# A shorter lead of the row-maximum stream in a two-layer attention kernel

## Chip, cores and metric

The kernel runs on one core of one Trainium2 chip. The metric is the device time of one execution in microseconds; lower is better. Engines are named as in the profile: PE is TensorE, DVE is VectorE, ACT is ScalarE, POOL is GpSimd, SP is SyncE, which issues all DMAs here.

## The reference

Two attention layers follow one another on 8 images of 256 channels and 32 x 32 pixels (1024 positions). Each layer does, per image:

```python
xn  = group_norm(x, 32 groups) * gamma + beta
qkv = einsum('bchw,oc->bohw', xn, w_qkv) + b_qkv      # 3 * 256 rows, split over 8 heads of 32 channels
m   = softmax(einsum('bhcs,bhct->bhst', q * scale, k * scale), axis=-1)
a   = einsum('bhst,bhct->bhcs', m, v)
out = x + einsum('bchw,oc->bohw', a, w_proj) + b_proj
```

All of it is fp32. The softmax needs, for each of 8 heads and 1024 queries of an image, the maximum over 1024 keys.

## The kernel before

**Tiling.** There are 16 blocks (2 layers x 8 images), and a block is two *slots*, one for each half of the heads (4 heads): 32 slots, numbered n. Slot n has block j = n // 2 and half g; even slots have g = 0, odd ones g = 1. A slot is 64 *units* u. Unit u does for TensorE, in this order, one `scores_t` (L390; the transposed scores of 128 keys by 512 queries that ScalarE turns into exponentials), at some units a piece of dense work, and one `scores_for_max` (L415), which computes scores a second time, queries along the partitions, so that VectorE can take maxima over keys (L702). Every eighth unit (u = 3, 11, ...) ends with `weighted_values` (L436), and units 11 and 43 have the sums of the softmax (L450), whose reciprocal VectorE works out in `divide`.

**The maxima run ahead.** Unit u of the slot runs `scores_for_max` for max unit w = `AHEAD` + u, which from w = 64 on belongs to the next slot. Eight max units (`MAX_GROUP`) make one *max row* e of the slot, 0 to 7: head e % 4 of query half e // 4. Max row e is complete when unit 8e + 7 - `AHEAD` has been reduced; VectorE then reduces once more and negates (L710), and SyncE copies the result with four DMAs of 128 elements from `neg_max` into an extra row of `qs` (`load_row`, L294). That row is subtracted in `scores_t` by the matmul itself. `scores_t` waits for it at the first unit of each head and half, u = 32 * (e // 4) + e % 4.

**SyncE's order** is written out by hand. It runs through a slot in eight passes, u = 0, 8, ..., 56; pass k does, in order and with the waits standing in the queue:

- k < 4: `stage_head(k)`: six DMAs that bring head k of the next slot's q and k from `stage_*` into `qs` and `ks` (L284). The one of k = 0 waits for `qkl_done`, VectorE's last split of q and k, at unit 3.
- `slot_row`: `load_row` of max row `row_at(0, u + ROWS_AT)`, which waits for `neg_done`.
- odd slots: in pass 0 the load of a block (L257, L258), in pass 1 that of the residual (L266, L268).
- even slots from 2 on, k < 4: `store_piece(k)` (L274), which waits for VectorE's residual add `project_out` (L769) of unit 10 + 8k.

The prologue computes the first `AHEAD` max units of slot 0 before its first `scores_t`. Three PSUM banks rotate under each kind of scores, so `scores_for_max` waits for the maximum of three units before.

Of the kernel before, what the change touches and what calls it, by code (L numbers as in the profile page):

```python
# [38 lines left out]
HG = HEADS // CT  # L39
# [13 lines left out]
ROW_DMAS = 16 * (NT // NH)  # L53
RING = 3
MAX_GROUP = HG * NH
LEAD = 8
AHEAD = NT * HG + LEAD

LATER = 1
# [1 line left out]
PV_TILES = 2  # L61
DENSE_AT = (6, 9)
SUMS_AT = 11
ROWS_AT = 7
STATS_AT = (23, 26, 28, 33)
GN_AT = 51
NORMALISE_AT = (13, 17, 25, 29)
# [85 lines left out]
def attention_layers(nc, x, w_qkv, w_proj, pars, bias_v, bias_proj, ident_in, group_in, out):  # L153
    nc.disable_value_cache = True
    ctx = ExitStack()
    with ctx:
# [96 lines left out]
        def _(sp):  # L253
# [23 lines left out]
            def stage_head(n, b, h):  # L277


                if h == 0:  # L280
                    sp.wait_ge(qkl_done, 4 * n + 4)
                for dst, parts in ((ks[b], ("kh", "kl", "kh")), (qs[b], ("qh", "qh", "ql"))):
                    for r, part in enumerate(parts):
                        sp.dma_start(dst[HD * r:HD * (r + 1), h, :].bitcast(F32),  # L284
                                     stage[part][HD * h:HD * (h + 1), :].bitcast(F32)).then_inc(staged[h], 16)

            def load_row(row, b, e):

                hf, h = e // HG, e % HG

                sp.wait_ge(neg_done, row + 1)
                for t in range(NT // NH):
                    c = hf * HALF + t * P
                    sp.dma_start(qs[b][MROW:MROW + 1, h, c:c + P].bitcast(F32), neg_max[:, h, t:t + 1].bitcast(F32),  # L294
                                 allow_slow_non_contiguous=True).then_inc(row_loaded[h], 16)

            def slot_row(s, u, has_next=True):
                e = row_at(0, u)
                if e < NT:
                    load_row(row_at(s.n, u), s.qk, e)  # L300
                elif has_next:
                    load_row(row_at(s.n, u), 1 - s.qk, e - NT)
# [8 lines left out]
            sp.dma_start(wp[:, :, :], w_proj[0]).then_inc(wproj_loaded, 16)  # L311
            for h in range(HG):
                stage_head(0, 0, h)
            for e in range(AHEAD // MAX_GROUP):
                load_row(e, 0, e)

            def slot(s, next_layer=None, dsrc=None, ddst=None, done_layer=None, has_next=True):
# [3 lines left out]
                for u in range(0, UNITS, MAX_GROUP):  # L321
                    if has_next and u < HG * MAX_GROUP:
                        stage_head(s.n + 1, 1 - s.qk, u // MAX_GROUP)
                    slot_row(s, u + ROWS_AT, has_next)
                    piece = u // MAX_GROUP
# [617 lines left out]
```

## Time and profile before

| | us |
|---|---|
| median of 3 runs | 2150.2 (2148.45 to 2152.59) |
| the profiled execution | 2148.45 |
| its span, first to last instruction | 2146.7 |
| TensorE matmul busy | 2088.2 (97%) |
| GpSimd busy | 1790.8 (83%) |
| VectorE busy | 1697.4 (79%) |
| ScalarE busy | 1239.3 (58%) |
| granted TensorE clock, mean of full speed | 0.99 |

Busy times are those of instructions; waits don't count. An engine's queue is in order: an instruction that waits holds back everything behind it on that engine. Times in the rows below are microseconds from the start of the span. SPq is SyncE's queue of DMA instructions: the second column of such a row is how long it took SyncE to issue them, and the landing comes later.

### The profile page before, as it was taken

To read this page: it belongs to the slowest core of one execution; us is meant where nothing else is said; L and a number is where in the kernel's file an instruction comes from. 1 tells how busy PE (TensorE), PEld (TensorE's weight loads), DVE (VectorE), ACT (ScalarE), POOL (GpSimd) and SP (SyncE) were. 2 spreads that over 40 slices of the span, in tenths; PEclk is the share of its full clock that TensorE was granted. 3 is DMA by queue.
4 is the path that set the end of the run, shared out by engine and by line. 5 is a ranking of instruction groups with operands and counts; after the bars stand their busy time and mean duration, and the time that the engine had idled before them with its cause. 6 is when DMAs were issued, how large, how long until landed. Compare 5 with 4: busy or idle time off the path is not lost.

```text
span 2146.7 us, 41842 instructions
## 1 busy us (share of the span) xinstructions
PE 2088.2 (97%) x10552; PEld 1148.7 (54%) x10552; DVE 1697.4 (79%) x2896; ACT 1239.3 (58%) x2321; POOL 1790.8 (83%) x567
## 2 busy tenths in 40 slices
PE   5999999999999999999999999999999999999997
PEld 3455555555555555555655555555555555555542
DVE  3888888788888888788887888878887788888871
ACT  2456656565565655656565565655656556565554
POOL 2498888898887988888987888978988888888895
PEclk8999999999999999999999999999999999999999
DMA  4332233422234332244422334322343222433210
GB/s 125 60 84 51 55 90 80 101 55 68 62 75 101 75 81 53 52 100 99 99 51 51 85 80 100 75 53 63 71 99 80 75 53 55 99 80 80 55 35 31
DMA packets 208771, 157.53 MB, mean 73 GB/s; under 512 B 166528, under 2 KB 166784, under 8 KB 208512
## 3 DMA queue, kind: packets, MB, share of 16 engines
q1 hardware_dynamic: 208512, 154.48, 31.6%
q8 instruction: 114, 1.87, 0.4%
q14 instruction: 145, 1.19, 0.2%
HBM read 36.39 MB, written 16.78 MB: 25 GB/s over the span
## 4 chain that ended last, share of the span: by engine, by line
PE 92%; POOL 4%; issue 1%; DVE 1%; ACT 1%; SPq 1%; DMA 0%; ACTq 0%; POOLq 0%; DVEq 0%
PE ps_t L390 24%; PE ps_m L415 21%; PE ps_v L436 21%; PE ps_d L458 10%; PE ps_m L450 6%; PE ps_d L473 5%; PE ps_d L466 5%; POOL acc L870 3%; DVE raw_max L702 1%; SPq L284 1%; ACT pt L625 1%; PE ps_m L458 0%; PE ps_t L481 0%; DMA par<-pars_dram 0%; ACT xn L657 0%
## 5 line engine op out<-in xcount | busy, mean ns | idle before, releaser
L625 ACT ACTIVATE pt<-ps_t 128x512 f32<-128x512 f32 x2048 | 1110.4, 599 | 836.7 <-PE ps_t L390 825.1
L702 DVE TENSOR_REDUCE raw_max<-ps_m 128x1 f32<-128x512 f32 x2048 | 1317.3, 685 | 303.5 <-PE ps_m L415 278.8
L870 POOL TENSOR_TENSOR acc<-acc,pt 128x2048 f32<-128x2048 f32 x317 | 1450.7, 4576 | 33.0 <-POOL gn_c L855 5.5
L415 PE MATMUL ps_m<-ks,qs 96*128 96x512 f32 x2048 | 991.4, 485 | 9.2 <-DVE raw_max L702 7.9
L390 PE MATMUL ps_t<-qs,ks 97*128 97x512 f32 x2048 | 844.0, 413 | 22.5 <-issue 16.0
L390 PEld LDWEIGHTS ps_t<-qs,ks 97*128 97x128 f32 x2048 | 390.0, 191 | 389.3 <-issue 178.6
L870 POOL TENSOR_TENSOR acc<-pt 128x2048 f32<-128x2048 f32 x64 | 292.5, 4570 | 263.1 <-ACT pt L625 263.1
L436 PE MATMUL ps_v<-pt,v 128*32 128x512 f32 x4096 | 492.0, 598 | 0.0
L415 PEld LDWEIGHTS ps_m<-ks,qs 96*128 96x128 f32 x2048 | 390.9, 191 | 185.0 <-DVE raw_max L702 106.9
L458 PE MATMUL ps_d<-xn,wq 128*128 128x512 f32 x500 | 262.6, 608 | 5.8 <-ACT xn L657 5.8
L436 PEld LDWEIGHTS ps_v<-pt,v 128*32 128x32 f32 x4096 | 113.6, 109 | 258.7 <-issue 189.6
L473 PE MATMUL ps_d<-att,wp 128*128 128x512 f32 x256 | 132.4, 599 | 3.6 <-DVE att L758 2.8
L466 PE MATMUL ps_d<-wq,xn 128*128 128x256 f32 x488 | 125.1, 378 | 0.0
L458 PEld LDWEIGHTS ps_d<-xn,wq 128*128 128x128 f32 x500 | 97.9, 196 | 30.6 <-issue 10.4
L466 PEld LDWEIGHTS ps_d<-wq,xn 128*128 128x128 f32 x488 | 92.3, 189 | 17.6 <-issue 0.5
L747 DVE STREAM_TRANSPOSE turned<-ps_m 128x512 f32<-128x512 f32 x64 | 45.9, 717 | 38.3 <-PE ps_m L450 37.6
L710 DVE TENSOR_REDUCE neg_max<-raw_max 128x4 fp32r<-128x8 f32 x256 | 41.3, 161 | 41.3 <-DVE raw_max L702 40.2
L450 PE MATMUL ps_m<-pt,ones 128*32 128x512 f32 x536 | 71.6, 610 | 0.2 <-DVE raw_max L702 0.2
L450 PE MATMUL ps_m<-acc,ones 128*32 128x512 f32 x512 | 67.6, 599 | 0.0
L719 DVE SCALAR_TENSOR_TENSOR stage_ql<-ps_d,par,stage_qh 128x512 fp32r<-128x512 f32 x63 | 47.3, 751 | 21.0 <-ACT stage_qh L644 15.3
L473 PEld LDWEIGHTS ps_d<-att,wp 128*128 128x128 f32 x256 | 49.1, 193 | 18.2 <-issue 5.3
L769 DVE SCALAR_TENSOR_TENSOR res<-ps_d,bp,res 128x512 f32<-128x512 f32 x64 | 47.5, 743 | 14.0 <-PE ps_d L473 14.0
(49 smaller groups left out, 534.8 us busy)
## 6 DMA issues: line engine op xcount, KB each, us to landing
ks<-stage_kh SPq DMA_DIRECT2D x256, 128.0 KB, 2.4
qs<-stage_qh SPq DMA_DIRECT2D x256, 128.0 KB, 2.4
ks<-stage_kl SPq DMA_DIRECT2D x128, 128.0 KB, 2.4
qs<-stage_ql SPq DMA_DIRECT2D x128, 128.0 KB, 2.4
qs<-neg_max SPq DMA_DIRECT2D x1024, 0.5 KB, 2.0
xn<-x_dram SPq DMA_DIRECT2D x16, 512.0 KB, 4.2
res<-x_dram SPq DMA_DIRECT2D x16, 512.0 KB, 4.3
between<-res SPq DMA_DIRECT2D x32, 256.0 KB, 2.3
```

What stands on the lines that cost most here:

```text
L390: pe.matmul(ps_t[score_bank(s.g, u)][:, :], ks[s.qk][0:KROWS + 1, h, t * P:(t + 1) * P], qs[s.qk][0:KROWS + 1, h, hf * HALF:(hf + 1) * HAL ...
L415: pe.matmul(ps_m[max_bank(u)][:, :], qs[b][0:KROWS, h, c:c + P], ks[b][0:KROWS, h, kf * HALF:(kf + 1) * HALF], start=True, stop=True).then ...
L436: mm = pe.matmul(ps_v[HD * h:HD * (h + 1), :], v[s.v][:, t, c:c + HD], pt[t % 4][:, h, :], start=(t == 0), stop=(t == NT - 1))
L450: mm = pe.matmul(ps_m[bank][HD * h:HD * (h + 1), :], ones[:, :], tile[:, h, :], start=(k == 0), stop=(k == len(tiles) - 1))
L458: mm = pe.matmul(bank[:, :], wq[:, kt, c:c + P], xn[parity][:, kt, hf * HALF:(hf + 1) * HALF], start=(kt == 0), stop=(kt == CT - 1))
L466: mm = pe.matmul(bank[:, t * C:(t + 1) * C], xn[parity][:, kt, (2 * r + t) * P:(2 * r + t + 1) * P], wq[:, kt, 2 * C:3 * C], start=(kt == ...
L473: mm = pe.matmul(ps_d[:, :], wp[:, kt, ct * P:(ct + 1) * P], att[:, kt, hf * HALF:(hf + 1) * HALF], start=(kt == 0), stop=(kt == CT - 1))
L625: act.activation(pt[t % 4][:, h, :], ps_t[score_bank(s.g, u)][:, :], ACT.Exp, scale=SCALE).then_inc(exp_done, 1)
L702: dve.tensor_reduce(raw_max[:, e % 2, t, kf:kf + 1], ps_m[max_bank(u)][:, :], AX.X, ALU.max)\
L719: dve.scalar_tensor_tensor(out=lo[:, cols], in0=bank[:, :], scalar=par[:, parity, 4 + 2 * which + g:5 + 2 * which + g], in1=hi[:, cols].bi ...
L769: dve.scalar_tensor_tensor(out=r, in0=ps_d[:, :], scalar=bp[:, ct:ct + 1], in1=r, op0=ALU.add, op1=ALU.add).then_inc(proj_done, 1)
L870: pool.tensor_tensor(acc[hf][:, :, :], a[:, :, :], pt[t % 4][:, :, :], ALU.add).then_inc(pool_added, 1)
```

## The change

`LEAD` goes from 8 to 4, and with it `AHEAD` from 40 to 36. `ROWS_AT` goes from 7 to 3, so that SyncE's passes load the rows that are then due, and the prologue's loop over rows has its bound written as `HG` (4), where it was `AHEAD // MAX_GROUP` (5 with the old lead). With the new numbers pass k loads max row 4 + k, where it loaded 5 + k.

```diff
-LEAD = 8
+LEAD = 4
 AHEAD = NT * HG + LEAD
 ...
-ROWS_AT = 7
+ROWS_AT = 3
 ...
             for h in range(HG):
                 stage_head(0, 0, h)
-            for e in range(AHEAD // MAX_GROUP):
+            for e in range(HG):
                 load_row(e, 0, e)
```

## Rows read from the trace of the kernel before

**Rows 1.** Busy time of the engines, and the chain that ended last (page):

```profile
PE 2088.2 (97%) x10552; PEld 1148.7 (54%) x10552; DVE 1697.4 (79%) x2896; ACT 1239.3 (58%) x2321; POOL 1790.8 (83%) x567
...
PE 92%; POOL 4%; issue 1%; DVE 1%; ACT 1%; SPq 1%; DMA 0%; ACTq 0%; POOLq 0%; DVEq 0%
PE ps_t L390 24%; PE ps_m L415 21%; PE ps_v L436 21%; PE ps_d L458 10%; PE ps_m L450 6%; PE ps_d L473 5%; PE ps_d L466 5%; POOL acc L870 3%; DVE raw_max L702 1%; SPq L284 1%; ACT pt L625 1%; PE ps_m L458 0%; PE ps_t L481 0%; DMA par<-pars_dram 0%; ACT xn L657 0%
```

**Rows 2.** The table of waits (who waited for whom: us in all, times, longest):

```profile
PE ps_m L415 <- DVE raw_max L702: 7.9, 10, 3.2
```

**Rows 3.** Timeline of TensorE's matmuls in slot 8 (start, us, what):

```profile
610.23 0.40 PE L390 MATMUL ps_t<-qs,ks 97*128 97x512 f32 x1
...
610.80 1.92 PE L436 MATMUL ps_v<-pt,v 128*32 128x512 f32 x16
...
617.75 0.40 PE L390 MATMUL ps_t<-qs,ks 97*128 97x512 f32 x1
```

**Rows 4.** Timeline of VectorE in slot 8:

```profile
610.64 0.74 DVE L769 SCALAR_TENSOR_TENSOR res<-ps_d,bp,res 128x512 f32<-128x512 f32 x1
611.30 1.28 DVE L702 TENSOR_REDUCE raw_max<-ps_m 128x1 f32<-128x512 f32 x2
...
616.67 0.16 DVE L710 TENSOR_REDUCE neg_max<-raw_max 128x4 fp32r<-128x8 f32 x1 [0.16 <-DVE raw_max L702]
```

**Rows 5.** Timeline of the DMAs that SyncE issues in slot 8:

```profile
605.01 0.57 SPq L284 DMA_DIRECT2D ks<-stage_kh  x1
...
608.16 0.60 SPq L284 DMA_DIRECT2D qs<-stage_ql  x1
609.37 2.45 SPq L294 DMA_DIRECT2D qs<-neg_max  x4
...
619.63 0.34 SPq L274 DMA_DIRECT2D between<-res  x1
```

**Rows 6.** Instructions on the tile `neg_max`: issue ns (min/median/max), and landing:

```profile
L294 SPq DMA_DIRECT2D qs<-neg_max x1024: 468/601/2017, 49.0 to 2095.9; - x171
...
DMA to landing us min/median/max: 1.9/2.0/4.7
```

**Rows 7.** Timeline of SyncE's DMAs in slot 9:

```profile
654.52 0.57 SPq L284 DMA_DIRECT2D ks<-stage_kh  x1
...
661.97 0.92 SPq L257 DMA_DIRECT2D xn<-x_dram  x2
662.92 1.68 SPq L258 DMA_DIRECT2D par<-pars_dram  x1
...
671.32 0.88 SPq L266 DMA_DIRECT2D res<-x_dram  x2
672.24 0.43 SPq L268 DMA_DIRECT2D bp<-bias_proj_dram  x1
```

**Rows 8.** Timeline of VectorE in slot 9:

```profile
679.54 1.50 DVE L702 TENSOR_REDUCE raw_max<-ps_m 128x1 f32<-128x512 f32 x2
```

**Rows 9.** Timeline of TensorE's matmuls in slot 9:

```profile
684.69 0.39 PE L390 MATMUL ps_t<-qs,ks 97*128 97x512 f32 x1
```

**Rows 10.** Timeline of TensorE at the start of slot 9:

```profile
650.19 0.49 PE L390 MATMUL ps_t<-qs,ks 97*128 97x512 f32 x1 [2.75 <-issue]
650.52 0.40 PE L415 MATMUL ps_m<-ks,qs 96*128 96x512 f32 x1
```

**Rows 11.** Timeline of TensorE at the end of the prologue:

```profile
71.68 3.19 PE L415 MATMUL ps_m<-ks,qs 96*128 96x512 f32 x5 [0.30 <-DVE raw_max L702]
74.67 0.63 PE L390 MATMUL ps_t<-qs,ks 97*128 97x512 f32 x1
```

**Rows 12.** Timeline of GpSimd in slot 0:

```profile
85.67 23.50 POOL L870 TENSOR_TENSOR acc<-acc,pt 128x2048 f32<-128x2048 f32 x5
```

**Rows 13.** Timeline of all engines around unit 46 of slot 8:

```profile
629.64 0.69 DVE L758 TENSOR_TENSOR att<-raw,ps_m 128x512 f32<-128x512 f32 x1
...
631.15 0.80 PE L415 MATMUL ps_m<-ks,qs 96*128 96x512 f32 x1
```

## The prediction, made before the changed kernel was run

> **What bounds the kernel now.** I read the page first. TensorE is busy for 97% of the span, and the chain that ended last runs through it for 92% and through GpSimd for 4% [rows 1]. The table of waits then says that TensorE hardly waits for the engine that reduces its results: the matmuls of L415 stood idle 7.9 us in all for VectorE's maxima, in 10 places [rows 2]. So in steady state the time is TensorE's own instruction stream: whatever holds that stream up is lost in full, and what merely moves on VectorE is worth next to nothing.
>
> After that I asked for the timelines of one even slot (number 8; its unit 27 starts with the matmul at 610.23 and its unit 35 with the one at 617.75, [rows 3]) on TensorE, VectorE and the DMA queue of SyncE, and for the same of the odd slot behind it. They are read for one question: which event has to be there when unit 35 starts? It is the landing of max row 7, whose head is 3. A max row e holds the negated maxima of one head and one half; `scores_t` waits for row 7 at unit 35 (t is 0, h is 3, second half) and for row 3 at unit 3.
>
> **What the change does.** `AHEAD` goes from 40 to 36, so every max unit is computed four units later against the `scores_t` that uses it. Row e is complete at unit 8e + 7 - `AHEAD`: row 7 at unit 23 before, at unit 27 after; row 11 (row 3 of the next slot) at 55 before and 59 after, needed at 67. Twelve units of lead become eight. `ROWS_AT` goes along, so that in pass k of SyncE's loop (u = 8k), behind `stage_head(k)`, row 4 + k is loaded and not 5 + k. No instruction is added or removed over the whole program, SyncE's DMAs included; the staging itself comes no later than before (`stage_head(3)` starts at 611.85) and is needed at unit 52; 4 max units go from the prologue into the last slot. But row 7 moves from pass 2, ahead of `stage_head(3)`, to pass 3, behind it. Rows 0 to 2 and 4 to 6 keep a lead of 15 units and more and cost nothing.
>
> **Even slots, by the times of slot 8.** One max row is four DMAs that take 2.45 us to issue, the fourth starting 1.85 us after the first (three of about 0.6), and landing 2.0 us after its issue in the median [rows 5, 6]. Before: row 7 is issued at 609.37, so it lands at 609.37 + 1.85 + 2.0 = 613.2, 4.5 us ahead of 617.75. After:
> - `stage_head(2)` ends at 608.16 + 0.60 = 608.76 [rows 5]; row 6, complete by then, is issued 608.8 to 611.25.
> - `store_piece(2)` waits for VectorE's residual add, 610.64 + 0.74 = 611.38 [rows 4]; with 0.34 of issue it ends at 611.8.
> - `stage_head(3)` is six DMAs: 605.01 to 608.76 is 3.75 us [rows 5]. It ends at 615.6.
> - Row 7 has been complete since about 612.9: maxima 26 and 27 end at 611.30 + 1.28 = 612.58 [rows 4], and the closing reduction takes 0.16 after a wait of 0.16, as it does in the row at 616.67. It now stands 2.7 us behind the staging in the queue. Issue 615.65, fourth DMA 617.5, landing 619.5.
> - Needed at 617.75 [rows 3]: TensorE stands 1.75 us.
>
> With a free queue it would have landed at 612.95 + 3.85 = 616.8, still 0.95 us early. So the queue order makes the stall, and the smaller lead alone does not.
>
> **Odd slots, by slot 9.** There are no stores to wait for, but a block load (two loads and `par`, 661.97 to 664.60) and a residual load (671.32 to 672.67) [rows 7]. SyncE's queue starts `stage_head(0)` at 654.52, because that waits for `qkl_done` as before, and then never comes to rest: 3.75 staging, 2.45 row 4, 0.3 + 2.65 block load, 3.8 staging, 2.5 row 5, 0.3 + 1.35 residual load, 3.8 staging, 2.5 row 6, 3.8 staging: 654.52 + 27.2 = 681.7. Row 7 was complete at about 680.5 (679.54 + 0.68 for the first of the two maxima, plus 0.32, [rows 8]). Its fourth DMA starts at 683.6 and lands at 685.6; needed at 684.69 [rows 9]: 0.9 us late.
>
> **Other terms.** SyncE's issues are sometimes longer: the issue of one DMA of a row takes up to 2.02 us in place of 0.60 [rows 6], and `par` took 1.68 where the like-sized `bp` took 0.43 [rows 7]. In the even slots only the ten issues behind the store's wait count, in the odd ones all. I put 0.25 us on an even slot and 0.4 on an odd one (estimates; bounds 0 and 1.4, the excess of one such issue). Restarting TensorE: the weight load of the waiting matmul is no longer hidden, as at 650.19, where the matmul takes 0.49 and not 0.40 and the next starts 0.33 later [rows 10]; with the wake-up I take 0.15 (bounds 0.1 and 0.3).
>
> Prologue: four max units fewer, which there run at VectorE's pace (five matmuls in 3.19 us up to the first `scores_t` at 74.67, [rows 11]), about 0.6 each: 2.4 us gained. Row 3 lands at about 74.9 as before; unit 3 would come at 74.8, so there is nothing more to lose. The first slot is then set by GpSimd, whose adds follow one another without a gap (85.67, 23.50 us for five, [rows 12]), which hides slot 0's own stall at unit 35. In the last slot, too, four more max units and a late row 7 lie mostly under such adds: between 0 and 2 us, taken as 0.
>
> VectorE: the closing reduction (0.16 and a wait of 0.16) moves from behind unit 7 of each eight to behind unit 3. Twice in a slot that is just ahead of `divide`, whose result TensorE wants at unit 14 or 46. At unit 46 of slot 8 the division ends at 629.64 + 0.69 = 630.33 and the matmul that waits for it starts at 631.15, 0.8 us later [rows 13]; everywhere else the reduction lies under the 1.92 us of `weighted_values` [rows 3]. I take 0; if all of it were exposed it would be 62 x 0.32 = 20 us. A gain is bounded by the 7.9 us of [rows 2].
>
> **Sum.** Even slots with stores, 2 to 30: 15 x (1.75 + 0.25 + 0.15) = 32.3. Odd slots 1 to 29: 15 x (0.9 + 0.4 + 0.15) = 21.8. Prologue -2.4. Together 51.7 us. The profiled execution took 2148.45 us, of which 2146.7 is the span; that makes 2200.2. The median of the three runs is 1.75 us above the profiled one, so I predict 2202 us.
>
> **Rivals.**
> - *Only the even slots stall.* The odd ones are late by just 0.9 us, on a chain of 27 us of issues; a thirtieth less and they are in time. 2150.2 + 32.3 - 2.4 = 2180.
> - *Landings behind a full DMA queue.* Rows have landed up to 4.7 us after their issue [rows 6], and in the new order row 7 goes out right behind six staging DMAs. If each lands 1.4 us later (3.4 for 2.0), the 30 slots lose 42 us more: 2244. Against it: 2.0 is the median of 1024 such DMAs, and no large transfer follows row 7 until the store at about 619.6 [rows 5, 6]. The Trainium skill ("DMA: Bandwidth & Descriptors", on queues, rings and completion order) says that a DMA's semaphore increment lands only after every earlier write of that DMA engine; by that rule row 7 could not land before the staging ahead of it has, which would give this rival's time wherever a backlog is left. The median of 2.0 does not show one: a row as close behind a staging as the one at 609.37 [rows 5] would have to be among the slow ones.
> - *Row 3 is late as well.* Its place in the eight units is that of row 7. By slot 8's rows a row is complete 2.7 us after its last unit starts (612.9 less 610.23) and lands 3.85 us later, and eight units take 7.52 us [rows 3, 4, 6]: 0.95 us early, with an empty queue ahead of it. A landing of 3.4 for 2.0 makes it 0.45 late in each of 30 slots, 13.5 us: 2215.
> - *The reduction ahead of `divide` is exposed*: 2202 + 20 = 2222.
> - *The clock falls in the stalls.* It did not at 650.19: 2.75 us of idle time, and the next matmul still took 0.40 us [rows 10]. I give it next to nothing.
> - *No stall, the other side.* If TensorE reaches unit 35 more than 1.75 us later against SyncE's queue than I reckon, or stagings issue faster, row 7 is in time. What is left is the prologue's 2.4 us and at most the 7.9 us of waits: 2140 to 2149.
>
> **How the numbers follow.** Both kinds of slot stall: 0.70 (own range 2191 to 2222: below without any slow issue and with 0.1 for a restart, above with one slow issue of 1.4 us in each odd slot and 0.3 for a restart). Only the even ones: 0.09. Full queue: 0.07. Row 3: 0.04. `divide`: 0.04. No stall: 0.06, half of it within 0.2% (4.3 us) of before, which is about what a measurement of this kernel can tell, and half below. The range 2174 to 2232 takes in the rest and leaves out no stall (0.06), the full queue (0.07) and some 0.05 for slots that stall more or less than any case says. Slower by over 0.2%: 0.94; within: 0.03; faster: 0.03.
>
> **What would show it.** In the changed kernel's profile: SyncE issues row 7 right behind the last `stage_ql` of `stage_head(3)`; `scores_t` has a wait for a DMA of `neg_max` once in each slot, 30 times, of 1.5 to 2.5 us in even and 0.5 to 2 in odd slots; the first `scores_t` starts at about 72.3 us. The prediction is wrong if these waits are missing, if they appear at unit 3 too, or if a slot grows without them.

## The result, and the profile after

The changed kernel takes 2240.55 us (median of 4 runs, 2229.6 to 2244.59), against 2151.39 us for the kernel before in the same rounds: a ratio of 1.0408, 95% interval 1.0368 to 1.0447. I had forecast 2202 us and a range of 2174 to 2232. The direction was right and the time lies above the range: 89 us lost where I had worked out 52.

The page of the changed kernel: busy time, and the chain that ended last; they answer to [rows 1].

```profile
PE 2123.1 (95%) x10552; PEld 1156.9 (52%) x10552; DVE 1700.2 (76%) x2896; ACT 1243.4 (56%) x2321; POOL 1790.2 (80%) x567
...
PE 64%; SPq 23%; issue 4%; DMA 3%; POOL 3%; DVE 2%; ACT 1%; ACTq 0%; DVEq 0%; POOLq 0%
PE ps_t L390 16%; PE ps_v L436 15%; PE ps_m L415 14%; SPq L284 13%; PE ps_d L458 10%; SPq L294 7%; PE ps_m L450 4%; PE ps_d L473 4%; DMA qs<-neg_max 3%; POOL acc L870 2%; SPq L257 1%; DVE raw_max L702 1%; DVE stage_kl L719 1%; DVE res L769 1%; SPq L266 1%
```

SyncE's queue, at 1% in [rows 1], now holds 23% of the chain, 13% of it in the stagings (L284) and 7% in the rows (L294). TensorE is busy for 35 us more although it has the same 10552 matmuls: part of the loss is inside its instructions and not between them.

The table of waits of the changed kernel (us in all, times, longest); the row of VectorE answers to [rows 2]:

```profile
PE ps_t L390 <- DMA qs<-neg_max: 55.7, 30, 3.0
...
PE ps_m L415 <- DVE raw_max L702: 7.4, 9, 3.5
```

`scores_t` waits for the landing of a max row 30 times, at unit 35 of slots 0 to 28 and of slot 30. Slot 29 has no block load ahead of its rows; its row 7 is issued 29.9 us into the slot (31.3 to 35.1 in the odd slots 1 to 27) and is in time. What makes the other slots wait is seen in the DMAs of SyncE in slot 8; they answer to [rows 5]:

```profile
635.53 0.34 SPq L274 DMA_DIRECT2D between<-res  x1
635.91 0.56 SPq L284 DMA_DIRECT2D ks<-stage_kh  x1
...
639.05 0.59 SPq L284 DMA_DIRECT2D qs<-stage_ql  x1
639.78 2.46 SPq L294 DMA_DIRECT2D qs<-neg_max  x4
643.04 0.34 SPq L274 DMA_DIRECT2D between<-res  x1
```

VectorE had closed row 7 long before:

```profile
636.71 0.16 DVE L710 TENSOR_REDUCE neg_max<-raw_max 128x4 fp32r<-128x8 f32 x1 [0.18 <-DVE raw_max L702]
```

It was complete at 636.87 and was issued at 639.78, behind `stage_head(3)`: 2.9 us in the queue. TensorE at unit 35 (slot 8 starts at 607.75 here), to be held against [rows 3] and against unit 34 of the kernel before, which is this row:

```profile
617.29 0.39 PE L390 MATMUL ps_t<-qs,ks 97*128 97x512 f32 x1
```

The changed kernel:

```profile
641.30 0.39 PE L390 MATMUL ps_t<-qs,ks 97*128 97x512 f32 x1
641.53 0.39 PE L415 MATMUL ps_m<-ks,qs 96*128 96x512 f32 x1
643.70 0.50 PE L390 MATMUL ps_t<-qs,ks 97*128 97x512 f32 x1 [1.78 <-DMA qs<-neg_max]
644.04 0.39 PE L415 MATMUL ps_m<-ks,qs 96*128 96x512 f32 x1
644.36 3.43 PE L436 MATMUL ps_v<-pt,v 128*32 128x512 f32 x16
647.72 0.64 PE L390 MATMUL ps_t<-qs,ks 97*128 97x512 f32 x1
```

Unit 35 starts 2.40 us after unit 34 where it was 0.46 before (617.75 less 617.29; 0.46 to 0.47 in all slots 1 to 30): 1.9 us lost, and I had worked out 1.75 plus 0.15 for the restart. But then `weighted_values` takes 3.43 us for the same 16 records that took 1.92 in [rows 3]. The windows around it (busy us and instructions of each engine, then granted clock, DMA share, GB/s):

```profile
640.00:644.60 4.60, 2.82 (x13) 1.38 (x15) 3.20 (x6) 2.00 (x5) 3.82 (x1) 1.00 0.39 97
644.60:648.00 3.40, 3.40 (x17) 0.72 (x10) 0.72 (x2) 0.23 (x1) 0.00 (x0) 0.51 0.08 6
648.00:652.00 4.00, 4.00 (x16) 2.80 (x16) 2.87 (x5) 3.41 (x7) 0.57 (x1) 0.99 0.03 0
```

The granted clock is 0.51 in the window behind the stall, so TensorE ran at 1.2 GHz and not at 2.4, and it is back in the next one. That cost `weighted_values` 1.5 us. Between the starts of slot 1 and slot 31 the trace's clock record has 21 such stretches, 71.7 us long in all, where the kernel before has two, 10.2 us in all. Fifteen of the 21 begin within 1.6 us of the start of a late unit 35 (twelve in even slots, three in odd ones). The other six are at loop ends: the program runs slots 1 to 28 as a loop of four slots, and at the start of slots 5, 9, 13, 17, 21 and 25 TensorE stands 2 to 3 us in either kernel. I come back to them below.

### The profile page after: what moved, and what is told of

It reads as the page before. It is cut to its first block, busy times and chain, and to the rows that moved or that the text cites. A ratio compares the mean times of both kernels' runs of the same rounds, so it can differ in the third digit from the quotient of the medians.

```text
span 2234.9 us, 41842 instructions
## 1 busy us (share of the span) xinstructions
PE 2123.1 (95%) x10552; PEld 1156.9 (52%) x10552; DVE 1700.2 (76%) x2896; ACT 1243.4 (56%) x2321; POOL 1790.2 (80%) x567
## 3 DMA queue, kind: packets, MB, share of 16 engines
q1 hardware_dynamic: 208512, 154.48, 30.2%
## 4 chain that ended last, share of the span: by engine, by line
PE 64%; SPq 23%; issue 4%; DMA 3%; POOL 3%; DVE 2%; ACT 1%; ACTq 0%; DVEq 0%; POOLq 0%
PE ps_t L390 16%; PE ps_v L436 15%; PE ps_m L415 14%; SPq L284 13%; PE ps_d L458 10%; SPq L294 7%; PE ps_m L450 4%; PE ps_d L473 4%; DMA qs<-neg_max 3%; POOL acc L870 2%; SPq L257 1%; DVE raw_max L702 1%; DVE stage_kl L719 1%; DVE res L769 1%; SPq L266 1%
## 5 line engine op out<-in xcount | busy, mean ns | idle before, releaser
L415 PE MATMUL ps_m<-ks,qs 96*128 96x512 f32 x2048 | 997.0, 488 | 8.0 <-DVE raw_max L702 7.4
L390 PE MATMUL ps_t<-qs,ks 97*128 97x512 f32 x2048 | 853.0, 418 | 77.1 <-DMA qs<-neg_max 55.7
L436 PE MATMUL ps_v<-pt,v 128*32 128x512 f32 x4096 | 511.7, 618 | 0.0
L415 PEld LDWEIGHTS ps_m<-ks,qs 96*128 96x128 f32 x2048 | 395.3, 193 | 175.3 <-DVE raw_max L702 93.6
L458 PE MATMUL ps_d<-xn,wq 128*128 128x512 f32 x500 | 267.8, 620 | 5.8 <-ACT xn L657 5.8
L458 PEld LDWEIGHTS ps_d<-xn,wq 128*128 128x128 f32 x500 | 99.1, 198 | 31.5 <-issue 10.9
L466 PEld LDWEIGHTS ps_d<-wq,xn 128*128 128x128 f32 x488 | 92.4, 189 | 17.2 <-issue 0.5
L710 DVE TENSOR_REDUCE neg_max<-raw_max 128x4 fp32r<-128x8 f32 x256 | 41.3, 161 | 38.8 <-DVE raw_max L702 37.7
```

The costliest lines, as they stand in the source:

```text
L390: pe.matmul(ps_t[score_bank(s.g, u)][:, :], ks[s.qk][0:KROWS + 1, h, t * P:(t + 1) * P], qs[s.qk][0:KROWS + 1, h, hf * HALF:(hf + 1) * HAL ...
L415: pe.matmul(ps_m[max_bank(u)][:, :], qs[b][0:KROWS, h, c:c + P], ks[b][0:KROWS, h, kf * HALF:(kf + 1) * HALF], start=True, stop=True).then ...
L436: mm = pe.matmul(ps_v[HD * h:HD * (h + 1), :], v[s.v][:, t, c:c + HD], pt[t % 4][:, h, :], start=(t == 0), stop=(t == NT - 1))
L458: mm = pe.matmul(bank[:, :], wq[:, kt, c:c + P], xn[parity][:, kt, hf * HALF:(hf + 1) * HALF], start=(kt == 0), stop=(kt == CT - 1))
L466: mm = pe.matmul(bank[:, t * C:(t + 1) * C], xn[parity][:, kt, (2 * r + t) * P:(2 * r + t + 1) * P], wq[:, kt, 2 * C:3 * C], start=(kt == ...
```

## The experiments

All ran on one core and are held against the kernel before run beside them (2151.9 to 2154.3 us). Three numbers of each trace are compared at the end of this section: the time from the start of slot 1 to that of slot 31, how much the steps from the start of unit 34 to that of unit 35 exceed 0.47 us (called the steps below), and the time at half clock.

**lead_only.** The shorter lead without the new order: pass k loads row 5 + k again, so row 7 goes out ahead of `stage_head(3)`.

```diff
-ROWS_AT = 3
+ROWS_AT = 4
...
-            for e in range(HG):
+            for e in range(HG + 1):
```

> The lead of 4 units alone: max rows are complete four units later, but SyncE issues row 7 ahead of the last staging, as in the kernel before. Queue-order theory (the stall is made by the staging ahead of the row): row 7 lands about 0.9 us ahead of unit 35, no wait for a DMA of neg_max at unit 35, granted clock back at full, 2146 to 2152 us. Lead theory (the shorter lead itself makes row 7 late): waits at unit 35 remain, 2200 to 2245 us.

Measured: 2182.01 us, ratio 1.0129 (1.0111 to 1.0146). Neither theory: of the even slots one alone waits at unit 35, where I had worked out none (slot 14, in which SyncE's queue also holds the loads of the second layer's weights); of the odd ones all from 1 to 27 do, 19.3 us in all.

**order_only.** The lead of 8 units with the new order.

```diff
-LEAD = 4
-ROWS_AT = 3
+LEAD = 8
+ROWS_AT = -1
```

> The lead stays at 8 units, but SyncE's pass k loads row 4 + k behind staging k, as in the changed kernel. Queue-order theory: row 7 is complete much earlier and is still issued only when the staging ahead of it is through, so the waits at unit 35 and the clock dips are those of the changed kernel, 2225 to 2245 us. Lead theory: 2148 to 2160 us.

Measured: 2239.13 us, ratio 1.0393 (1.0373 to 1.0413): the changed kernel's time. TensorE waits and slot 8's queue (it starts at 609.81), of this kernel:

```profile
PE ps_t L390 <- DMA qs<-neg_max: 51.1, 29, 2.4
```

```profile
641.17 0.60 SPq L284 DMA_DIRECT2D qs<-stage_ql  x1
641.91 2.46 SPq L294 DMA_DIRECT2D qs<-neg_max  x4
```

```profile
645.81 0.50 PE L390 MATMUL ps_t<-qs,ks 97*128 97x512 f32 x1 [1.84 <-DMA qs<-neg_max]
```

Its row 7 is complete four units earlier and is issued 32.1 us into the slot all the same (32.0 in the changed kernel: 639.78 less 607.75). The new queue order makes the whole loss with the old lead too.

**fill6.** The changed kernel with six matmuls ahead of the wait for the row, into the bank that the waiting matmul overwrites; they change nothing in the output.

```diff
+FILL_AT, FILL = 35, 6
...
                 if t == 0:
+                    if u == FILL_AT:
+                        for _ in range(FILL):
+                            pe.matmul(ps_t[score_bank(s.g, u)][:, :], ks[s.qk][0:KROWS + 1, 0, 0:P],
+                                      qs[s.qk][0:KROWS + 1, 0, 0:HALF], start=True, stop=True)
```

> The changed kernel with six matmuls of no use ahead of unit 35's wait for row 7 (about 0.24 us each, 1.4 us, less than the wait of 2 us). Clock theory (about 22 stretches of 3.4 us at half clock cost some 37 us beside the waits): the landing of row 7 is no earlier, TensorE is busy in most of the wait, the dips go, 2198 to 2212 us. Rival (the excess over my sum is all waiting, the dips cost nothing): 2235 to 2250 us. If the six matmuls were longer than the wait they would add up to 20 us in the odd slots.

Measured: 2218.93 us, ratio 1.0296 (1.0274 to 1.0318): 22 us quicker than the changed kernel by the medians, 13 by the profiled executions (2223.49 for 2236.67), with 192 matmuls more. Half clock falls from 71.7 to 23.9 us, which gives back 24 us; the steps at unit 35 grew by 11 us, 6 of it in odd slots, where six matmuls are nearly as long as the wait or longer (slot 29 has no wait and pays 1.4 us). Seven stretches are left, six at loop ends and one behind unit 35 of slot 28. I had expected 2198 to 2212 us; the longer steps account for most of what is missing.

**fill_even.** Eight matmuls, in the even slots alone.

> The changed kernel with eight matmuls of no use (1.9 us) ahead of unit 35's wait in even slots alone, where the wait is 2.3 us. Clock theory: the step from unit 34 to 35 keeps its length in even and odd slots, the half-clock stretches of the even slots go and those of the odd ones stay, 2212 to 2228 us. Rival (half clock is not brought on by the idle wait): as many half-clock stretches as in the changed kernel, 2236 to 2246 us.

Measured: 2223.11 us, ratio 1.0347 (1.0311 to 1.0384). TensorE around unit 35 of slot 8 (which starts at 600.87; the added lines shift the numbers, L391 are the added matmuls, L395 is `scores_t`, L441 `weighted_values`), and a window behind it:

```profile
634.89 2.00 PE L391 MATMUL ps_t<-qs,ks 97*128 97x512 f32 x8
636.81 0.50 PE L395 MATMUL ps_t<-qs,ks 97*128 97x512 f32 x1
637.15 0.40 PE L420 MATMUL ps_m<-ks,qs 96*128 96x512 f32 x1
637.48 1.92 PE L441 MATMUL ps_v<-pt,v 128*32 128x512 f32 x16
```

```profile
637.00:641.00 4.00, 4.00 (x24) 1.77 (x24) 1.64 (x4) 1.73 (x4) 0.00 (x0) 1.00 0.22 70
```

Unit 35 starts 2.38 us after unit 34 (634.43), as late as in the changed kernel, but nothing idles, the clock stays at 1.00 and `weighted_values` takes 1.92 us again. The steps of the even slots sum to 34.4 us in this kernel and to 34.2 in the changed one, and no half-clock stretch follows a stall of an even slot any more, where there were twelve; seven begin at stalls of odd ones. The medians are 17 us apart and the profiled executions 14. Between slots 1 and 31 the gain is 7 us: half clock falls from 71.7 to 41.0 us, which gives back 15, and the steps of the odd slots, which have no added matmul, happen to be 6.6 us longer. So idle time, and not late rows, brings on the dips of the even slots, and their price comes on top of the waits.

**split2, split4.** The changed kernel with the last two, or four, of the six DMAs of `stage_head(3)` behind row 7.

```diff
...
-                        stage_head(s.n + 1, 1 - s.qk, u // MAX_GROUP)
+                        stage_head(s.n + 1, 1 - s.qk, u // MAX_GROUP, range(4 if u == 24 else 6))
                     slot_row(s, u + ROWS_AT, has_next)
+                    if has_next and u == 24:
+                        stage_head(s.n + 1, 1 - s.qk, 3, range(4, 6))
```

(Here for two; with four it is `range(2 ...)` and `range(2, 6)`. The new argument of `stage_head` says which of its six DMAs are issued.)

> The changed kernel with the last two of the six DMAs of the fourth staging issued behind row 7 (row 7 goes out 1.25 us earlier). Waits at unit 35 fall from about 2.1 us to about 0.9 us, 30 times: 37 us less. If time follows the waits alone: 2200 to 2206 us. If the clock dips go with the shorter stalls as well: 2165 to 2185 us.

> The changed kernel with four of the six DMAs of the fourth staging behind row 7 (it goes out 2.5 us earlier, if complete). Even slots: complete at 29.5 us into the slot, landing 33.4, needed at 34.0: no wait. Odd slots: issued at about 30.5, needed at 34.4; with a landing of 2.0 in time, with one of 3.0, as in lead_only where staging follows the row, up to 1 us late in each of 15. So 2152 to 2172 us: nearer the low end if the contention of the four DMAs behind is small.

Measured: split2 2166.05 us, ratio 1.0056 (1.0038 to 1.0075); split4 2154.51 us, ratio 1.0004 (0.9993 to 1.0016), as quick as the kernel before. Two DMAs, 1.25 us of issue, in another place take 75 us off the changed kernel's median. In the profiled executions it is 60: 34 us of steps at unit 35, and half clock goes from 71.7 to 13.7 us, worth another 29. Not one of split2's stalls at unit 35 (up to 2.2 us, most under 1.3) is followed by a dip.

**lead_late.** Against lead_only: SyncE waits for row 7's landing before it issues `stage_head(3)`.

```diff
+                        if u == 24:
+                            sp.wait_ge(row_loaded[HG - 1], ROW_DMAS * (NH * s.n + NH))
                         stage_head(s.n + 1, 1 - s.qk, u // MAX_GROUP)
```

> The lead of 4 with the order of the kernel before, and SyncE waits for the landing of row 7 before it issues the fourth staging, in every slot. If the odd slots of lead_only stall because the staging issued right behind the row delays its landing (2.8 to 3.3 us in place of 2.0): row 7 lands 2.0 us after issue in odd slots too and is in time or at most 0.3 us late; no clock dips outside the prologue, 2146 to 2156 us. Rival (the odd slots stall because the row is complete too late whatever follows it, or because the queue ahead of it is full): 2170 to 2185 us as lead_only. Stalls elsewhere (unit 52, which needs the fourth staging) would show as new waits.

Measured: 2179.84 us, ratio 1.0137 (1.0115 to 1.016). My theory of a staging that comes behind the row and delays it fell: nothing comes behind it here and the odd slots still wait 17.5 us.

**res_late.** Against lead_only: the residual load of odd slots from pass 1 to pass 3.

```diff
-                    if s.g == 1 and piece == 1:
+                    if s.g == 1 and piece == 3:
```

> lead_only with one step moved: the residual load of odd slots (1 MB, three DMAs) goes from pass 1 to pass 3, behind row 7, the fourth staging and row 8. In lead_late row 7 landed 2.1 to 4.0 us after its issue in odd slots with nothing issued behind it, so the delay has to come from what stands ahead of it. Backlog theory: without the residual load ahead, row 7 lands about 2.0 us after issue at about 29.9 + 1.85 us into the slot, in time for unit 35 (34.4): waits of odd slots go from 19 us to under 5, 2149 to 2158 us. Rival (the third staging alone ahead of the row is enough, or the staging behind it): 2165 to 2182 us.

Measured: 2156.03 us, ratio 1.0021 (1.0009 to 1.0032); the odd slots wait 0.1 us in all (the 3.0 us of the even ones are slot 14 again). Slot 3 of the two kernels side by side, up to row 7 (the last line). First lead_late, where the slot starts at 262.96: its queue, two windows and the landing of row 7's DMAs (the last column is the median from issue to landing).

```profile
287.61 1.06 SPq L266 DMA_DIRECT2D res<-x_dram  x2
...
289.19 0.56 SPq L284 DMA_DIRECT2D ks<-stage_kh  x1
...
293.21 2.72 SPq L294 DMA_DIRECT2D qs<-neg_max  x4
```

```profile
289.00:293.00 4.00, 4.00 (x25) 1.89 (x25) 3.72 (x8) 1.59 (x4) 3.92 (x2) 1.00 0.97 325
293.00:298.00 5.00, 4.25 (x19) 3.20 (x17) 4.76 (x8) 3.24 (x7) 4.92 (x2) 1.00 0.51 101
```

```profile
qs<-neg_max SPq DMA_DIRECT2D x4, 0.5 KB, 3.0
```

Then res_late, where the slot starts at 262.38:

```profile
290.02 0.59 SPq L284 DMA_DIRECT2D qs<-stage_ql  x1
292.25 2.45 SPq L294 DMA_DIRECT2D qs<-neg_max  x4
```

```profile
289.00:293.00 4.00, 4.00 (x26) 1.95 (x25) 3.73 (x8) 2.10 (x5) 3.92 (x2) 1.00 0.66 147
```

```profile
qs<-neg_max SPq DMA_DIRECT2D x4, 0.5 KB, 2.0
```

With the residual load ahead, the DMA engines are busy for 97% of the window from 289 to 293, and the row's DMAs land 3.0 us after issue; without it they are at 66% and the row lands after 2.0. This agrees with the rule weighed in the prediction (the Trainium skill, "DMA: Bandwidth & Descriptors", on queues, rings and completion order: the semaphore increment lands only after earlier writes of that engine). No run here tells that rule from a plain sharing of busy engines.

The one move takes away a second thing as well. Over the 15 odd slots of lead_late, row 7 is issued 9.7 us in all after it is complete, since the queue is still busy, and its fourth DMA lands 10.9 us in all later than 2.0 us after its issue; in res_late both sums are under 0.5 us. So the odd slots' wait is made by SyncE's queue and by the landing, in about equal parts, and the residual load stands behind both.

**The account.** Slots 1 to 30 in each trace, us; the last column is the one before it less that of the kernel before.

| kernel | steps at unit 35, even / odd | half clock | slots 1 to 30 | more than before |
|---|---|---|---|---|
| before | 0 / 0 | 10.2 | 1938.7 | |
| changed | 34.2 / 24.1 | 71.7 | 2023.5 | 84.8 |
| order_only | 32.4 / 23.3 | 81.9 | 2031.2 | 92.5 |
| fill_even | 34.4 / 30.7 | 41.0 | 2016.3 | 77.6 |
| fill6 | 38.8 / 30.2 | 23.9 | 2011.7 | 73.0 |
| lead_only | 2.4 / 19.3 | 37.5 | 1969.3 | 30.6 |
| lead_late | 3.1 / 17.5 | 23.9 | 1961.5 | 22.8 |
| split2 | 17.2 / 7.4 | 13.7 | 1962.6 | 23.9 |
| split4 | 1.0 / 1.5 | 23.9 | 1942.9 | 4.2 |
| res_late | 3.0 / 0.1 | 30.7 | 1945.8 | 7.1 |

Steps plus half of the additional half-clock time give the last column within 7 us in every row. For the changed kernel: 58.3 + (71.7 - 10.2) / 2 = 89.1 for 84.8. Only order_only, with its lead of 8, comes out below; the kernels with a lead of 4 come out 2 to 6 us above. Most of that is a gain of the shorter lead: from unit 27 to 28 they take 4.6 to 5.0 us less over slots 1 to 30 than the two kernels with a lead of 8. What makes this gain is open.

Half clock differs from one execution to the next. The profiled execution of the kernel before has a granted clock of 0.990, and its other executions lie between 0.984 and 0.990, so a few stretches more or fewer in a row of the table say nothing. The five executions of the changed kernel lie at 0.972 to 0.974. By these shares some 60 us are lost to the clock there and some 30 us in the kernel before (an estimate, from 2240 x 0.027 and 2152 x 0.0135), which is the same difference as in the two traces.

No kernel here beats the one before; split4 comes out even with it.

## Why the prediction was wrong

- *The queue order makes the stall.* Right for this change, and the runs show it twice: order_only has the changed kernel's time with the old lead, and four DMAs moved (split4) take it all away.
- *Even slots.* 15 x (1.75 + 0.25 + 0.15) = 32.3 us was the sum; the steps measure 34.2.
- *Odd slots.* 21.8 us forecast, 24.1 measured. The average is close, though slot 29 does not stall and the others lose 0.6 to 3.2 us, since the longer issues of SyncE fall unevenly (one of 0.5 us more than usual ahead of row 7 in slot 9, two of 1.5 and 0.8 in slot 21).
- *The clock falls in the stalls.* This is the step that failed. I gave it next to nothing, since after 2.75 us of idle time at 650.19 the next matmul still took 0.40 us [rows 10]. Behind the stalls at unit 35 TensorE fell to half clock, and fill_even takes the dips of the even slots away with their waits left as they are. The account puts the step at (71.7 - 10.2) / 2 = 31 us, about 26 of them in the 15 stretches at unit 35 and 5 at loop ends. The row was also read too early and too narrowly. The same stall at the same loop end, in the changed kernel (TensorE's timeline at the start of slot 9):

```profile
677.64 0.49 PE L390 MATMUL ps_t<-qs,ks 97*128 97x512 f32 x1 [2.49 <-issue]
677.97 0.39 PE L415 MATMUL ps_m<-ks,qs 96*128 96x512 f32 x1
...
680.22 0.63 PE L390 MATMUL ps_t<-qs,ks 97*128 97x512 f32 x1
680.64 0.63 PE L415 MATMUL ps_m<-ks,qs 96*128 96x512 f32 x1
```

```profile
678.80:682.10 3.30, 3.30 (x11) 1.72 (x11) 2.08 (x4) 1.88 (x5) 0.45 (x1) 0.50 0.01 2
```

Here too the next matmul takes 0.39 us, and the clock falls 1.1 us later. In the kernel before it did not fall at this place, and fell at two of the six loop ends; in the changed kernel it fell at all six. One stall without a dip says little. The mean clock of 0.99 of the kernel before meant that its trace held stretches at half clock, and the prediction took no account of where they were.
- *Prologue, -2.4 us.* Not there: the first `scores_t` starts at 74.92, not at 72.3, and slot 0 takes 60.0 us, not 57.3. Start, slot 0 and the rest from slot 31 on come to 211.3 us, against 208.0 before. Kernels with the very same prologue on TensorE started that unit anywhere from 70.9 (fill_even) to 77.4 us (lead_only), with stretches at half clock in different places. So a term of 2 us there is below what single profiles can tell. But slot 0 takes 58.6 us or more in every kernel with a lead of 4, and 57.3 and 57.4 in the two with a lead of 8; the prediction had taken its loss as hidden under GpSimd.
- *Row 3.* Early everywhere, by 0.8 us in most slots (0.95 was worked out) and by 0.1 to 0.4 in a few, so that rival did not come in.
- *The reduction ahead of `divide`.* Not exposed: the idle time of L415 for VectorE is 7.4 us, with 7.9 before, and the steps at units 14 and 46 are those of before.
- *Full DMA queue.* Not in the changed kernel, where row 7 lands 2.0 us after its issue in nearly all slots. But I said that the smaller lead alone would make no stall. That holds for even slots only. In lead_only's odd slots the row stands right behind 1 MB of residual and a staging, is issued up to 2.1 us after it is complete, lands up to 3.8 us after its issue and is late; res_late shows it by moving that one load. The trace of the kernel before had it already: the fourth DMA of row 7 landed 2.2 to 4.7 us after its issue in the odd slots, with more than 1 us in hand. The prediction held the median of all rows, 2.0 us, against this rival; the median of the odd slots' row 7 would have spoken for it.

In numbers: waits 58.3 for the 54.1 of both kinds of slot, clock 31 for 0, prologue, slot 0 and the end 3.3 for -2.4. That is 92 for the 52 of the sum; the two profiled executions are 88 us apart, and the gain at unit 27 is what the account leaves out.

## What to carry to other kernels

When a lead is shortened, look at what stands ahead of each transfer in its issuing queue before looking at the lead: two DMAs of 0.6 us each in another place were worth 75 us here. A stall of 2 us on a busy TensorE, met once in 65 us, should be priced at its length plus a share for half clock (here behind 15 of 29, worth as much again as half the waiting), and that share is to be read from all such stalls of the trace and not from one. And a small transfer on which an engine waits should not follow a megabyte.

## What was not expected of the hardware

- Behind 15 of the 29 stalls at unit 35 of slots 1 to 30, all of 1.6 to 3.0 us, the granted clock fell to half; behind the 14 others, of 0.6 to 3.2 us, it did not. Filled with matmuls of no use, even slots' stalls of the same length left it at full in fill_even, and all but one in fill6. Such matmuls made the kernel 17 and 22 us faster by the medians, 14 and 13 by the profiled executions.
- DMAs of 512 bytes landed 2.0 us after issue at a DMA share of 0.66 in the window before them and 3.0 us after it at 0.97 (slot 3 of res_late and lead_late).
- TensorE's prologue, of one and the same instruction order, varied by 6.5 us between kernels, at half clock in different places.
